# Moving q's scale, the folds, low parts and high parts in a decoder layer on eight cores

## The chip, the cores and the metric

One Trainium2 chip, all 8 cores, one launch. Each core computes 4 of the 32 sequences; nothing is exchanged between cores. The time is the device time in microseconds of the slowest core, from launch to end.

## The reference

One pre-norm decoder layer on x of 32 x 64 x 128, in float32:

```
x = x + attn(layernorm(x))          # linear attention: a state per head decays and takes in v k^T
x = x + xattn(layernorm(x), ctx)    # cross-attention, 16 heads of 8, rotary, causal and padding mask
x = x + ffn(layernorm(x))           # one shared and 8 routed experts of width 256, top 2 by sigmoid gate

q = rope(Q @ Wq.T); k = rope(K @ Wk.T); v = V @ Wv.T
attn = softmax(mask(q k^T / sqrt(8))); out = attn v; return out @ Wo.T + bo
h = silu(x @ We1) * (x @ We3); out = (shared + sum_e w_e * (h_e @ We2_e)) / 3
```

## The kernel before

Each core holds 256 tokens as two tiles of 128. The five engines each run one hand-written instruction list, and semaphores tie them together, so the order within a list is the order of execution: an instruction that waits holds everything behind it on its engine.

The steps around the change, in order of time:

- **Rotation of q.** TensorE multiplies by Wq (L659), VectorE rotates (`rotate`, L919 and L922). The second layer norm is not applied to x. Its centring is folded into Wq, and its division is folded into the softmax's scale: `q_scale` = (8 (var + eps))^(-1/2), made by GpSimd in three small instructions (L390, L393, L395) from VectorE's variance (`aggr_done[1]`) and a padding term.
- **Scores and softmax.** The 8 banks of scores are treated in five pieces (`PIECES`: tile 0 in two of two banks; tile 1 in one of two and two of one). For each piece VectorE takes the maximum (L943) and subtracts it (L948), ScalarE takes the exponential with `q_scale` as its scale (`exp_piece`, L498), TensorE turns the result (L688), ScalarE copies it out of PSUM (`turn_piece`, L503), and TensorE multiplies by the values (`values`, L699). The maximum and the shift don't need `q_scale`.
- **Row sums.** For pieces 0 to 2 (`FOLDED`) GpSimd first folds the 64 probabilities of a row in two steps to 16 (L402, L404), then VectorE sums (`sum_up`, L955). Pieces 3 and 4 are summed by VectorE alone (L958). Per tile VectorE inverts the sums (`invert`, L966) and copies each inverse to 8 columns (`widen`, L970). TensorE turns that (`spread_inv`, L707), ahead of the values of pieces 3 and 4 in its list, and VectorE multiplies (`divide`, L975).
- **Output and third norm.** TensorE makes the output product (L720), VectorE the statistics, GpSimd the power -1/2 (`inv_std`, L350), VectorE normalises (L983), TensorE turns (L557), ScalarE rounds x to a high part (`x_hi`, L526) and VectorE makes the low part (`low_part`, L988).
- **Feed-forward.** Products are made of high and low parts of x and of the weights (L760), two matrices for each of 9 experts. High parts of the weights are ScalarE's (`high_weights`, L478), low parts GpSimd's for experts 0 to 5 (`low_weights`, L372) and VectorE's, within the stage, for experts 6 to 8 (L1034). A low part waits for the high part of its expert. These parts need nothing from attention, and fill places in the lists of ScalarE and GpSimd.
- **Gate.** GpSimd's `gate_e` (L411) waits for `neg_logit` (L1049) of VectorE; the weights of the experts come from it.

TensorE's `keep_busy` (L545) issues products of zeros in some gaps.

Of the kernel before, what the change touches and what calls it, by code (L numbers as in the profile page):

```python
# [19 lines left out]
NT = TOK // 128  # L20
# [8 lines left out]
NX = SHARED + EXPERTS  # L29
# [16 lines left out]
            at_norm=1)  # L46


HIGH_EARLY = 1
LOW_EARLY, LOW_ROTATED, LOW_MIDDLE, LOW_BEFORE_NORM = 1, 2, 4, 6  # L50
DVE_LOWS = {3: 6, 4: 7, 5: 8}
W_LOADS = 3

# [15 lines left out]
def build(nc, a, out):  # L69
    ctx = ExitStack()  # L70
    with ctx:
# [3 lines left out]
        def sem(name):  # L75
            return ctx.enter_context(nc.semaphore(name))
# [210 lines left out]
        late_lo_ready = sem("late_lo_ready")  # L287
# [14 lines left out]
        def tile(j):  # L302
            return slice(128 * j, 128 * j + 128)

        def by_batch(ap):
            return ap.rearrange("q (b n) -> q b n", n=SEQ)

        def decay_rows(r):
            return retention[:, 2 * r:2 * r + 2].unsqueeze(2).unsqueeze(3).broadcast_to([128, 2, BATCH, SEQ - 1])
# [23 lines left out]
        @block.gpsimd  # L333
        def _(pool):

            pool.memset(zero[:, :], 0.0).then_inc(warm_ready, 1)
            pool.memset(neg_half[:, :], -0.5).then_inc(half_ready, 1)
            pool.memset(all_ones[:, :], 1.0).then_inc(ident_ready, 1)
            pool.wait_ge(ident_ready, 1)
            pool.affine_select(ident, all_ones[:, :], pattern=[[-1, 128]], compare_op=ALU.is_equal, fill=0.0, base=0,  # L340
                               channel_multiplier=1).then_inc(ident_ready, 1)
            pool.memset(euler[:, :], float(np.e)).then_inc(half_ready, 1)
            pool.memset(decay[:, :, :, 0:1], 0.0).then_inc(decay_zero, 1)
            pool.memset(vblk.ap(), 0.0).then_inc(vblk_zero, 1)
            pool.wait_ge(half_ready, 2)

            def inv_std(s, t):

                pool.wait_ge(var_done[s], t + 1)
                pool.tensor_tensor(rstd[s][:, t:t + 1], var_eps[s][:, t:t + 1], neg_half[:, :], ALU.pow).then_inc(rstd_done[s], 1)  # L350

            for t in range(NT):
                inv_std(0, t)


            pool.wait_ge(lam_step, 3)
            for r in range(POOL_DECAY):
                pool.tensor_copy(decay[:, 2 * r:2 * r + 2, :, 1:], decay_rows(r)).then_inc(decay_ready, 1)

            pool.wait_ge(loaded["small"], 16)  # L360
            for n, table in enumerate((rope_cos, rope_sin)):
                pool.wait_ge(k_raw_done, n + 1)
                pool.tensor_tensor(by_batch(k_parts[:, n]), by_batch(k_raw[:, n]), table.unsqueeze(1).broadcast_to([128, BATCH, SEQ]),
                                   ALU.mult).then_inc(k_part, 1)
            pool.wait_ge(k_part, 2)
            pool.tensor_tensor(k_rope[:, :], k_parts[:, 0], k_parts[:, 1], ALU.add).then_inc(k_rot, 1)

            def low_weights(experts):

                for e in experts:  # L370
                    pool.wait_ge(w_hi_ready, e + 2)
                    pool.tensor_tensor(w_in_lo[:, e], w_in[:, e], w_in_hi[:, e].bitcast(F32), ALU.subtract).then_inc(w_lo_ready, 1)  # L372


            pool.wait_ge(kq_out, 2)
            for r, part in POOL_READS:
                pool.wait_ge(state_done, r + 1)
                width = part.stop - part.start
                pool.tensor_tensor(prod[:, r, :, part], state[:, r, :, part],  # L379
                                   qT[:, part].unsqueeze(1).broadcast_to([128, 2, width]), ALU.mult).then_inc(pool_prod_done, 1)  # L380

            pool.wait_ge(w_hi_ready, 1)
            pool.tensor_tensor(wg_lo, wg, wg_hi.bitcast(F32), ALU.subtract).then_inc(w_lo_ready, 1)
            low_weights(range(LOW_EARLY))


            pool.wait_ge(q_rot, NT)
            low_weights(range(LOW_EARLY, LOW_ROTATED))
            pool.wait_ge(aggr_done[1], NT)
            pool.tensor_scalar(eps_hd[:, :], mean_var[1][:, :, 1], EPS, float(HD), ALU.add, ALU.mult).then_inc(scale_step, 1)  # L390
            pool.wait_ge(poison_ready, 1)
            pool.wait_ge(scale_step, 1)
            pool.tensor_tensor(var_eps[1][:, :], eps_hd[:, :], poison[:, :], ALU.add).then_inc(scale_step, 1)  # L393
            pool.wait_ge(scale_step, 2)
            pool.tensor_tensor(q_scale[:, :], var_eps[1][:, :], neg_half[:, :].broadcast_to([128, NT]), ALU.pow).then_inc(rstd_done[1], 1)  # L395
            low_weights(range(LOW_ROTATED, LOW_MIDDLE))


            for n in range(FOLDED):
                j, g0, g1 = PIECES[n]  # L400
                pool.wait_ge(probs_done, n + 1)
                pool.tensor_tensor(fold_2[:, n], probs[:, j, g0:g1, :, 0:SEQ // 2], probs[:, j, g0:g1, :, SEQ // 2:SEQ], ALU.add).then_inc(fold_done, 1)  # L402
                pool.wait_ge(fold_done, 2 * n + 1)
                pool.tensor_tensor(fold_4[:, n], fold_2[:, n, :, :, 0:SEQ // 4], fold_2[:, n, :, :, SEQ // 4:SEQ // 2], ALU.add).then_inc(fold_done, 1)  # L404
            low_weights(range(LOW_MIDDLE, LOW_BEFORE_NORM))

            for t in range(NT):
                inv_std(2, t)

            pool.wait_ge(neg_logit_done, 1)  # L410
            pool.tensor_tensor(gate_e.ap(), euler[:, :].unsqueeze(2).broadcast_to([128, NT, EXPERTS]), neg_logit.ap(), ALU.pow).then_inc(gate_exp, 1)  # L411

        @block.scalar
        def _(act):
# [60 lines left out]
            def high_weights(experts):  # L475
                for e in experts:
                    act.wait_ge(loaded_w_in[e // w_piece], 16)
                    act.activation(w_in_hi[:, e], w_in[:, e], ACT.Copy).then_inc(w_hi_ready, 1)  # L478

            act.activation(wg_hi, wg, ACT.Copy).then_inc(w_hi_ready, 1)  # L480
            high_weights(range(HIGH_EARLY))

# [4 lines left out]
            for t in range(NT):  # L487
                act.wait_ge(xT_done[1], t + 1)
                act.activation(x1_biased[:, tile(t)], xT[1][:, tile(t)], ACT.Identity, bias=bo).then_inc(biased_done, 1)
            high_weights(range(HIGH_EARLY, NX))  # L490


            def exp_piece(n):
# [6 lines left out]
            def turn_piece(n):  # L500
                j, g0, g1 = PIECES[n]
                act.wait_ge(probs_turned, n + 1)
                act.activation(probsT[:, j, g0:g1], turn_bank[n].rearrange("q (k e n) -> q k e n", k=2, e=SIDES)[:, 0:g1 - g0], ACT.Copy).then_inc(probsT_done, 1)  # L503

            def raw_values(j):
                act.wait_ge(av_mm, LAST_PIECE[j] + 1)
                act.activation(y_raw[:, tile(j)], y_bank[j], ACT.Copy).then_inc(y_raw_done, 1)
# [8 lines left out]
            exp_piece(4)  # L516
            turn_piece(3)
            turn_piece(4)
            for j in range(NT):
                raw_values(j)  # L520


            act.activation(table_ready[:, 1:2], neg_half[:, :], ACT.Silu)
            for t in range(NT):
                act.wait_ge(xn_turned[2], t + 1)
                act.activation(x_hi[:, tile(t)], xn_bank[2][t], ACT.Copy).then_inc(x_hi_done, 1)  # L526
# [11 lines left out]
        def _(pe):  # L538
# [231 lines left out]
            def first_hidden(dst):  # L770

                pe.wait_ge(x_hi_done, NT)
                for f in range(FCH):
                    part(dst, 0, 0, f, w_in_hi, x_hi, f == 0, False)
                    part(dst, 0, 0, f, w_in_lo, x_hi, False, False)
                pe.wait_ge(x_lo_done, NT)
                for f in range(FCH):
                    m = part(dst, 0, 0, f, w_in_hi, x_lo, False, True)
                m.then_inc(h1_mm, 1)
# [5 lines left out]
            gates(0)  # L785

            def up(e):
                if e < LOW_BEFORE_NORM:
                    pe.wait_ge(w_lo_ready, e + 2)
                else:  # L790
                    pe.wait_ge(late_lo_ready, e - LOW_BEFORE_NORM + 1)
                if e == 1:

                    pe.wait_ge(x_done[2], NT)
                if e >= 2:

                    pe.wait_ge(silu_done, e - 1)
                if e == 0:
                    first_hidden(h1_bank[0])
                    gates(1)  # L800
                else:
                    hidden(h1_bank[e % 2], e, 0, h1_mm)
                if e >= 2:
                    pe.wait_ge(hid_done, e - 1)
                hidden(h3_bank[e % 2], e, 1, h3_mm)
# [359 lines left out]
```

## Time and profile before

| | |
|---|---|
| time, median of 3 runs | 61.95 us (61.69 to 62.41) |
| the profiled execution | 62.17 us |
| its span, slowest core (core 5) | 60.2 us (all cores 59.0 to 60.2) |
| granted clock of TensorE | 1.0 on all eight cores |
| busy: TensorE, VectorE, ScalarE, GpSimd | 51.7, 40.3, 29.8, 26.6 us |
| chain of waits by engine | TensorE 56%, GpSimd 12%, DMA 10%, VectorE 9%, ScalarE 5% |

The span runs from the first to the last instruction of the core; the time of an execution is some 2 us more. Times in rows are microseconds from the span's start on core 5. In a timeline, a bracket behind a row gives how long the engine was idle ahead of it and what released it; "x2" stands for two instructions one behind the other, whose ends overlap the next one's start a little.

### The profile page before, as it was taken

To read this page: it belongs to the slowest core of one execution; us is meant where nothing else is said; L and a number is where in the kernel's file an instruction comes from. 1 tells how busy PE (TensorE), PEld (TensorE's weight loads), DVE (VectorE), ACT (ScalarE), POOL (GpSimd) and SP (SyncE) were. 2 spreads that over 40 slices of the span, in tenths; PEclk is the share of its full clock that TensorE was granted. 3 is DMA by queue.
4 is the path that set the end of the run, shared out by engine and by line. 5 is a ranking of instruction groups with operands and counts; after the bars stand their busy time and mean duration, and the time that the engine had idled before them with its cause. 6 is when DMAs were issued, how large, how long until landed. Compare 5 with 4: busy or idle time off the path is not lost.

```text
span 60.2 us, 1254 instructions; the slowest of 8 cores (59.0 to 60.2 us)
## 1 busy us (share of the span) xinstructions
PE 51.7 (86%) x447; PEld 41.0 (68%) x447; DVE 40.3 (67%) x110; ACT 29.8 (49%) x72; POOL 26.6 (44%) x42
## 2 busy tenths in 40 slices
PE   4997499986999989388959869999999999999940
PEld 1342187764798934157547339999999999999920
DVE  0745324999990499996495853559997968835750
ACT  0470360699997999999806534224033033032100
POOL 5607560099985457999999520891000000000000
DMA  0699998999999500000000000000000000000002
GB/s 0 162 144 223 282 277 273 324 314 323 302 292 341 201 6 5 5 0 0 11 0 0 0 0 0 0 0 0 0 11 0 0 0 0 0 0 0 0 13 74
DMA packets 1896, 5.39 MB, mean 90 GB/s; under 512 B 355, under 2 KB 1123, under 8 KB 1763
## 3 DMA queue, kind: packets, MB, share of 16 engines
q1 hardware_dynamic: 1597, 4.92, 26.8%
q10 hardware_dynamic: 294, 0.41, 3.4%
q8 instruction: 3, 0.05, 0.3%
q14 instruction: 2, 0.02, 0.1%
HBM read 5.20 MB, written 0.13 MB: 88 GB/s over the span
## 4 chain that ended last, share of the span: by engine, by line
PE 56%; POOL 12%; DMA 10%; DVE 9%; ACT 5%; issue 3%; SPq 1%; POOLq 0%
PE banks L760 22%; PE banks L821 13%; DMA wqkv<-in_wqkv 10%; PE banks L601 7%; POOL w_in_lo L372 6%; PE banks L587 3%; POOL fold L402 2%; ACT w_gamma L452 2%; POOL fold L404 2%; PE banks L562 1%; PE banks L699 1%; DVE q_parts L919 1%; PE banks L707 1%; PE banks L628 1%; POOL q_scale L395 1%
## 5 line engine op out<-in xcount | busy, mean ns | idle before, releaser
L535 ACT ACTIVATE silu<-banks 128x512 f32<-128x512 f32 x9 | 5.4, 600 | 14.0 <-PE banks L760 14.0
L760 PE MATMUL banks<-x_hi,w_in_hi 128*128 128x256 f32 x36 | 10.9, 303 | 0.0
L760 PE MATMUL banks<-x_hi,w_in_lo 128*128 128x256 f32 x36 | 10.1, 281 | 0.0
L760 PE MATMUL banks<-x_lo,w_in_hi 128*128 128x256 f32 x36 | 10.0, 282 | 0.0
L1029 DVE TENSOR_TENSOR hid<-banks,silu 128x512 f32<-128x512 f32 (+1 forms) x10 | 6.3, 635 | 5.0 <-ACT silu L535 3.7
L821 PE MATMUL banks<-w,hid 128*128 128x128 f32 x72 | 9.4, 275 | 0.0
L821 PEld LDWEIGHTS banks<-w,hid 128*128 128x128 f32 x72 | 8.8, 191 | 0.0
L372 POOL TENSOR_TENSOR w_in_lo<-w_in,w_in_hi 128x512 fp32r<-128x512 f32 x6 | 7.5, 1270 | 1.9 <-DVE q_rope L922 1.6
L545 PE MATMUL banks<-const-float32-0.0,zero 128*128 128x512 bf16 x22 | 7.5, 465 | 0.3 <-DVE stats L834 0.3
L760 PEld LDWEIGHTS banks<-x_hi,w_in_hi 128*128 128x128 f32 x36 | 6.8, 189 | 0.1
L760 PEld LDWEIGHTS banks<-x_hi,w_in_lo 128*128 128x128 f32 x36 | 6.8, 190 | 0.0
L760 PEld LDWEIGHTS banks<-x_lo,w_in_hi 128*128 128x128 f32 x36 | 6.7, 188 | 0.0
L545 PEld LDWEIGHTS banks<-const-float32-0.0,zero 128*128 128x128 bf16 x22 | 2.4, 118 | 4.2 <-issue 2.1
L1044 DVE SCALAR_TENSOR_TENSOR x<-banks,weight,x 128x128 f32<-128x128 f32 x16 | 4.9, 343 | 0.2
L478 ACT ACTIVATE w_in_hi<-w_in 128x512 fp32r<-128x512 f32 x9 | 4.9, 618 | 0.0
L411 POOL TENSOR_TENSOR gate_e<-euler,neg_logit 128x16 f32<-128x16 f32 x1 | 2.9, 2907 | 2.9 <-DVE neg_logit L1049 2.9
L601 PE MATMUL banks<-prod,w_gamma 128*128 128x128 f32 x32 | 4.1, 282 | 0.0
L601 PEld LDWEIGHTS banks<-prod,w_gamma 128*128 128x128 f32 x32 | 3.8, 191 | 0.5 <-POOL prod L379 0.4
L884 DVE TENSOR_TENSOR banks<-banks,kT 128x512 f32<-128x512 f32 x4 | 2.6, 684 | 1.9 <-PE banks L587 1.9
L688 PE MATMUL banks<-ident,probs 128*128 128x128 f32 x16 | 2.7, 290 | 1.4 <-ACT probs L498 1.4
L379 POOL TENSOR_TENSOR prod<-state,qT 128x512 f32<-128x512 f32 (+1 forms) x4 | 3.9, 1004 | 0.0
L896 DVE TENSOR_TENSOR_SCAN state<-decay,banks 128x512 f32<-128x512 f32 x3 | 3.6, 1213 | 0.0
(134 smaller groups left out, 95.7 us busy)
## 6 DMA issues: line engine op xcount, KB each, us to landing
w_in<-in_w_in SPq DMA_DIRECT2D x3, 768.0 KB, 10.3
w<-in_w SPq DMA_DIRECT2D x1, 1152.0 KB, 14.6
outp<-in_outp SPq DMA_DIRECT2D x1, 640.0 KB, 8.1
kv<-in_kv ACTq DMA_DIRECT2D x1, 320.0 KB, 6.6
cross<-in_cross SPq DMA_DIRECT2D x1, 224.0 KB, 6.6
wqkv<-in_wqkv SPq DMA_DIRECT2D x1, 192.0 KB, 6.1
x<-in_x SPq DMA_DIRECT2D x1, 128.0 KB, 3.0
out<-x SPq DMA_DIRECT2D x2, 64.0 KB, 1.6
```

What stands on the lines that cost most here:

```text
L372: pool.tensor_tensor(w_in_lo[:, e], w_in[:, e], w_in_hi[:, e].bitcast(F32), ALU.subtract).then_inc(w_lo_ready, 1)
L379: pool.tensor_tensor(prod[:, r, :, part], state[:, r, :, part], qT[:, part].unsqueeze(1).broadcast_to([128, 2, width]), ALU.mult).then_inc ...
L411: pool.tensor_tensor(gate_e.ap(), euler[:, :].unsqueeze(2).broadcast_to([128, NT, EXPERTS]), neg_logit.ap(), ALU.pow).then_inc(gate_exp, 1)
L478: act.activation(w_in_hi[:, e], w_in[:, e], ACT.Copy).then_inc(w_hi_ready, 1)
L535: act.activation(silu[:, e % 2], h1_bank[e % 2].rearrange("q (f n) -> q f n", f=FCH), ACT.Silu).then_inc(silu_done, 1)
L545: mm(dst, zero_bf, zeros, start=True, stop=True, skip_group_check=True)
L601: m = mm(attn_bank[t], w_gamma[:, 2 * r + i, :], prod[:, r, i, tile(t)], start=False, stop=(r == IP - 1 and i == 1), skip_group_check=True)
L760: return mm(dst[:, TOK * f:TOK * f + TOK], w[:, e, which, 128 * f:128 * f + 128], x_part[:, :], start=start, stop=stop, skip_group_check=True)
L821: m = mm(down_bank[e % 2][t], hid[:, e % 2, f, tile(t)], w2[:, e, f, :], start=(f == 0), stop=(f == FCH - 1), skip_group_check=True)
L896: dve.tensor_tensor_scan(out, decay[:, 2 * r:2 * r + 2].rearrange("q i b n -> q (i b n)"), pair_bank[r], 0.0, ALU.mult, ALU.add).then_inc( ...
L1029: dve.tensor_tensor(hid[:, e % 2, f], h3_bank[e % 2].rearrange("q (f n) -> q f n", f=FCH)[:, f], silu[:, e % 2, f], ALU.mult).then_inc(hid ...
L1044: dve.scalar_tensor_tensor(x[2][:, t, :], down_bank[e % 2][t], share, x[2][:, t, :], ALU.mult, ALU.add).then_inc(added, 1)
```

## The change

On GpSimd the low part of expert 1 no longer stands between q's rotation and q's scale. Behind the scale stands one low part (expert 1), where there were two (2 and 3); the folds follow, then low parts 2 and 3, then the third norm's `inv_std`, then low parts 4 and 5, which stood ahead of it, and then `gate_e`. On ScalarE four high parts (experts 1 to 4) stand ahead of the exponentials, where there were eight; 5 and 6 stand between the two `raw_values`, and 7 and 8 behind the table load for Silu, ahead of x_hi. TensorE's waits are renamed and keep their values.

```diff
-HIGH_EARLY = 1
-LOW_EARLY, LOW_ROTATED, LOW_MIDDLE, LOW_BEFORE_NORM = 1, 2, 4, 6
+HIGH_EARLY, HIGH_MIDDLE, HIGH_LATE = 1, 5, 7
+LOW_EARLY, LOW_MIDDLE, LOW_FOLDED, LOW_POOL = 1, 2, 4, 6
...
             pool.wait_ge(q_rot, NT)
-            low_weights(range(LOW_EARLY, LOW_ROTATED))
             pool.wait_ge(aggr_done[1], NT)
...
-            low_weights(range(LOW_ROTATED, LOW_MIDDLE))
+            low_weights(range(LOW_EARLY, LOW_MIDDLE))
...
-            low_weights(range(LOW_MIDDLE, LOW_BEFORE_NORM))
+            low_weights(range(LOW_MIDDLE, LOW_FOLDED))
 
             for t in range(NT):
                 inv_std(2, t)
+            low_weights(range(LOW_FOLDED, LOW_POOL))
...
-            high_weights(range(HIGH_EARLY, NX))
+            high_weights(range(HIGH_EARLY, HIGH_MIDDLE))
...
-            for j in range(NT):
-                raw_values(j)
+            raw_values(0)
+            high_weights(range(HIGH_MIDDLE, HIGH_LATE))
+            raw_values(1)
 
 
             act.activation(table_ready[:, 1:2], neg_half[:, :], ACT.Silu)
+            high_weights(range(HIGH_LATE, NX))
...
-                if e < LOW_BEFORE_NORM:
+                if e < LOW_POOL:
                     pe.wait_ge(w_lo_ready, e + 2)
                 else:
-                    pe.wait_ge(late_lo_ready, e - LOW_BEFORE_NORM + 1)
+                    pe.wait_ge(late_lo_ready, e - LOW_POOL + 1)
```

## Rows read from the trace of the kernel before

**Rows 1.** Chain of waits in order of time: start us, length us, what.

```profile
21.74 0.07 issue
21.81 1.27 POOL w_in_lo L372
...
24.49 2.47 POOL w_in_lo L372 x2
...
28.95 0.47 POOL fold L404
...
30.30 0.42 DVE inv_wide L970
...
36.30 0.96 PE banks L760 x6
```

**Rows 2.** TensorE's timeline: start us, length us, engine, line, operation [idle before, releaser].

```profile
25.31 1.27 PE L688 MATMUL banks<-ident,probs 128*128 128x128 f32 x8 [0.92 <-ACT probs L498]
...
30.76 0.49 PE L707 MATMUL banks<-ident,inv_wide 128*128 128x128 f32 x2 [0.72 <-DVE inv_wide L970]
```

**Rows 3.** Timeline of GpSimd (POOL), 23 to 41 us.

```profile
23.17 0.19 POOL L390 TENSOR_SCALAR eps_hd<-mean_var 128x2 f32<-128x2 f32 x1
...
26.92 0.73 POOL L402 TENSOR_TENSOR fold<-probs 128x256 f32<-128x256 f32 x1
...
30.17 0.46 POOL L404 TENSOR_TENSOR fold<-fold 128x128 f32<-128x128 f32 x1
30.59 2.50 POOL L372 TENSOR_TENSOR w_in_lo<-w_in,w_in_hi 128x512 fp32r<-128x512 f32 x2
33.76 1.20 POOL L350 TENSOR_TENSOR rstd<-var_eps,neg_half 128x1 f32<-128x1 f32 x2 [0.67 <-DVE var_eps L842]
37.88 2.91 POOL L411 TENSOR_TENSOR gate_e<-euler,neg_logit 128x16 f32<-128x16 f32 x1 [2.93 <-DVE neg_logit L1049]
```

**Rows 4.** Timeline of VectorE (DVE), 22 to 34 us.

```profile
22.05 0.30 DVE L838 BATCH_NORM_AGGREGATE mean_var<-stats 128x2 f32<-128x6 f32 x2
...
22.96 0.69 DVE L948 TENSOR_TENSOR probs<-banks,smax 128x512 f32<-128x512 f32 x1
...
24.28 0.69 DVE L948 TENSOR_TENSOR probs<-banks,smax 128x512 f32<-128x512 f32 x1
...
25.61 0.69 DVE L948 TENSOR_TENSOR probs<-banks,smax 128x512 f32<-128x512 f32 x1
...
27.46 0.42 DVE L948 TENSOR_TENSOR probs<-banks,smax 128x256 f32<-128x256 f32 x1
...
29.44 0.29 DVE L955 TENSOR_REDUCE row_sum<-fold 128x8 f32<-128x128 f32 x1 [0.94 <-POOL fold L404]
...
30.21 0.50 DVE L970 COPY inv_wide<-inv_sum 128x128 f32<-128x128 f32 x1
...
31.55 0.39 DVE L970 COPY inv_wide<-inv_sum 128x128 f32<-128x128 f32 x1
...
32.97 0.30 DVE L979 BATCH_NORM_STATS2 stats<-banks 128x6 f32<-128x128 f32 x1
```

**Rows 5.** Timeline of ScalarE (ACT), 20 to 36 us.

```profile
20.38 4.26 ACT L478 ACTIVATE w_in_hi<-w_in 128x512 fp32r<-128x512 f32 x8
24.55 1.32 ACT L498 ACTIVATE probs<-probs,q_scale 128x512 f32<-128x512 f32 x2
...
26.50 0.71 ACT L498 ACTIVATE probs<-probs,q_scale 128x512 f32<-128x512 f32 x1
...
32.11 0.28 ACT L507 ACTIVATE y_raw<-banks 128x128 f32<-128x128 f32 x1 [2.04 <-PE banks L699]
...
35.24 0.28 ACT L526 ACTIVATE x_hi<-banks 128x128 fp32r<-128x128 f32 x1 [1.34 <-PE banks L557]
```

**Rows 6.** Start of the program: GpSimd's last memset, then VectorE's copy.

```profile
1.53 0.95 POOL L344 MEMSET vblk<- 128x1024 f32 x1
...
1.93 0.69 DVE L853 COPY spread<-row_of 128x256 f32<-128x256 f32 x1
```

## The prediction

> **What bounds the kernel now.** I read the chain of waits first, since GpSimd and ScalarE are busy for less than half the span and their shares alone would say that nothing here matters. Between the rotation of q and the attention output the chain lies almost unbroken on GpSimd: a low part, q's scale, two more low parts, the folds, and from the fold of the second piece over VectorE's sums to the copy that widens the inverse sums [rows 1]. Then TensorE's timeline: it finishes the values of piece 2 and stands idle 0.72 us until that copy is there, and spreads the inverse at 30.76 [rows 2]. So 30.76 is the mark: what this stage gains is how much earlier `spread_inv(0)` starts. Everything behind it (values of pieces 3 and 4, the output product, the third norm, and from 36.30 on the feed-forward stage, where the chain is all TensorE's) follows at fixed distances as long as no other engine is late. Then the timelines of GpSimd, VectorE and ScalarE, to see what each could do sooner [rows 3 to 5].
>
> **GpSimd, q's scale.** The low part of expert 1 (1.27 us) leaves its place ahead of the scale. The scale's three instructions then wait for `aggr_done[1]`, which comes at 22.05 + 0.30 = 22.35 [rows 4]; GpSimd wakes 0.07 to 0.08 behind VectorE (the chain's step at 21.74), and from `eps_hd`'s start at 23.17 to the scale's end at 24.49 it is 1.32 [rows 1, 3]. Scale ready at 22.35 + 0.08 + 1.32 = 23.75 instead of 24.49: 0.74 earlier.
>
> **ScalarE, high parts.** Four of the eight high parts leave this place: at 4.26 / 8 = 0.53 each it is free at 20.38 + 4 x 0.53 = 22.5, not 24.64 [rows 5]. Both engines held the exponentials (24.49 and 24.55), so neither edit alone would move exponential 0; together it starts at 23.8, with its shifted scores there at 22.96 + 0.69 = 23.65. That reaches TensorE's first turns, but nothing behind them, for exponential 1 waits for the shift that ends at 24.97, and exponential 2 for the one that ends at 26.30 [rows 4, 5]. VectorE's five maxima and shifts run without a gap to 27.88 and nothing in the change makes them earlier. So exponential 2 starts at 26.32 to 26.38 against 26.50: ScalarE's later steps, and TensorE's turns and values behind them, gain only 0.12 to 0.18; I take 0.15. TensorE was done with piece 2's values at 30.76 - 0.72 = 30.04, so it is ready at 29.9 (29.7 if the inverse's product may start under the tail of the values before it).
>
> **GpSimd, the folds.** One low part (1.24) lies between scale and folds: first fold at 23.75 + 1.23, say 24.95. Each pair of folds takes (30.59 - 26.92) / 3 = 1.22 [rows 3]. The pairs begin at 24.95, 26.18 and 27.40; exponential 0 ends at 24.5, exponential 1 at 25.0 + 0.71 = 25.7, exponential 2 at 26.35 + 0.71 = 27.06, so none of them makes GpSimd wait. The third pair ends at 28.65 instead of 30.63, the second at 27.45 instead of 29.42: the folds gain 2.0, far more than can be used.
>
> **What is late next: VectorE and the copy.** VectorE is free of shifts at 27.88 and both sums of half 0 have their folds. The first sum starts at 27.8 to 27.9, the second 0.2 to 0.3 later, and from the second sum's start to that of the widening copy it is 30.21 - 29.44 = 0.77 [rows 4]: the copy is reached at 28.8 to 29.0. Its own price decides the result, and the rows show it in one situation only: GpSimd at work beside it. The same copy takes 0.50 once and 0.39 once; the first ends at 30.71, 0.12 after GpSimd's next instruction began (30.59), and the second ends at 31.94, with the two low parts' seam near 30.59 + 1.23 = 31.82, again 0.12 before [rows 3, 4]. At the start of the program a copy of 256 elements runs from 1.93 to 2.62 while GpSimd's memset ends at 2.48, 0.14 before [rows 6]. Three ends, each tied to the end of a GpSimd instruction, and two lengths for one shape: I read this as a copy that is held until the GpSimd instruction in progress is over, and then needs little. In the changed kernel GpSimd starts the low part of expert 2 at 28.63, just ahead of the copy's turn, and its seam with that of expert 3 is at 28.63 + 1.23 = 29.86. So the copy ends at 29.86 + 0.12 = 29.98, and the inverse is spread at 29.98 + 0.05 = 30.03, later than TensorE's 29.9. Gain 30.76 - 30.03 = 0.73.
> The Trainium skill (SBUF — State Buffer, Who interferes with whom) has such a rule: VectorE and GpSimd share one pair of SBUF ports under an exclusive lock, a copy in a two-port mode needs it, and whoever comes second blocks until the other's instruction is over. By that rule the sum is the one above; without it, it is the first rival below. The trace agrees with it in the three copies.
>
> **Cover for the rest.** Low parts 2 and 3 now run from 28.63 to 31.1, and the third norm's first `inv_std` waits for VectorE until 33.76 - 0.73 = 33.0 [rows 3]. Low parts 4 and 5 (2.50) now lie between the rstd and `gate_e`: 34.2 to 36.7, and `gate_e` could begin at 37.88 - 0.73 = 37.15; 0.4 of cover, and low part 4 is read only by the products of the fifth of nine experts. The waits of low parts on high parts are met (high 5 by 30.9, low 5 starts at 35.4). High parts 5 and 6 (1.07) go into ScalarE's idle ahead of `raw_values(1)`, which is 2.04 now and 2.04 - 0.73 + 0.15 = 1.46 then. High parts 7 and 8 (1.07) go behind the table load, into the 1.34 of idle ahead of x_hi, whose two ends move together: 0.27 stays [rows 5]. With that gone, each 0.1 more on ScalarE would cost 0.1 at the end. The constants of the semaphore waits in `up` keep their value of 6. No DMA is moved. The granted clock is 1.0 on every core, the 2.4 GHz level, across TensorE's pause of 0.92 us ahead of its first turn [rows 2], and the change makes no longer pause. Every moved instruction is taken at its old length: it does the same work, and only the copy's length differs between two runs of one shape.
>
> **Sum.** The profiled execution: 62.17 - 0.73 = 61.44. It lies 0.22 above the median of the runs shown, whose measure I keep: 61.95 - 0.73 = 61.22. About 1% (0.62 us) is what a measurement of this kernel can tell from no change.
>
> **Rivals.**
> (1) The copy isn't held. Then it ends by 29.4 at the latest, TensorE's own readiness rules, and the gain is 0.72 + 0.15 = 0.87, up to 1.2 if the product need not start from a standstill and runs under the values' tail: 60.75 to 61.1. For it: two lengths, 0.39 and 0.50, could be noise of a broadcast copy; and it also comes about if GpSimd is 0.15 to 0.3 later than I have it, so that the copy slips in before the low part. Against: the three ends. Chance 0.20.
> (2) Worse holding: with two low parts back to back the copy does not get in at the seam, but waits for both, to 31.15; the spread then comes at 31.2, 0.45 to 0.5 later than now: 62.4. Against: the second copy did get in at the seam. Chance 0.06.
> (3) Slower by the low parts 4 and 5. They now run just when VectorE normalises tile 1 and makes x's low parts; if those are held as the copy is, both `low_part` end only at 36.7 + 0.3 = 37.0, and the first feed-forward product, at 36.30 now [rows 1], comes at least 0.7 late: 62.7 to 62.9. It decides from the point where an instruction that reads PSUM is held too. Against: the statistics that read PSUM at 32.97 took 0.30 under a low part [rows 4, 3], and a shift at 24.28 took 0.69, like that at 22.96 with no low part beside it. Chance 0.05.
> (4) The change does only part of what it says: exponential 2 or a fold waits on something that I don't see, the gain is 0.1 to 0.5: 61.5 to 61.85. For it: some gaps that I count on are small (exponential 1 ends 0.4 ahead of its fold, x_hi has 0.27 on ScalarE). Against: the folds gain 2.0, of which only 0.7 is needed. Chance 0.12.
>
> **How the numbers follow.** The held copy has 0.57, with a gain of 0.6 to 0.85. The range takes in cases 1 and 4: 60.6 to 61.8. Leaving out (2), (3) and the outermost of (1) and (4) leaves out less than 2 in 10. Faster by over 1% needs a gain above 0.62: three quarters of the held case and nearly all of (1), 0.62. Slower by over 1%: (3) and a part of (2), 0.07. The rest, 0.31, is within 1%.
>
> **What would show it.** In the new trace: q_scale's end 1.4 behind the end of VectorE's aggregate; exponential 0 no longer against the high parts, exponential 2 right behind the third shift; the last fold about 1 us ahead of the copy's end; the first `inv_wide` copy lasting over 1 us with its end just behind the seam of two low parts, and the second held likewise to the end of low part 3; TensorE idle 0.1 to 0.3 ahead of L707's line. A first copy of 0.2 to 0.4 would be rival 1. x_hi still released by TensorE, not preceded at once by a high part. I am wrong if the copy's length doesn't depend on GpSimd, or if the high parts behind the table load reach x_hi.

## The result, and the profile after

The changed kernel is a little faster, by 1.2%: ratio 0.9884 to the kernel before, 95% interval 0.986 to 0.9907; medians 61.41 against 62.17 us over 12 runs each. Taken again on the chip beside other kernels it had 0.9811 (0.9764 to 0.9858) and 0.9882 (0.9851 to 0.9913).

The chain of waits of the changed kernel, core 5 (start us, length us, what), answers to [rows 1]:

```profile
27.41 0.42 DVE probs L950
27.83 0.40 DVE row_sum L957 x2
...
28.50 0.28 DVE row_sum L960
28.78 1.26 DVE inv_wide L972
...
30.09 0.49 PE banks L709 x2
...
35.62 0.94 PE banks L762 x6
```

GpSimd has left this stretch of the chain. VectorE carries it: its maxima and shifts to 27.83, then its sums, then a single step of 1.26 us, the copy that widens the inverse. What held the chain is now inside VectorE's row, and the reader finds it only by asking what GpSimd did at that time. GpSimd's timeline, against [rows 3]:

```profile
22.48 0.19 POOL L389 TENSOR_SCALAR eps_hd<-mean_var 128x2 f32<-128x2 f32 x1 [2.33 <-DVE mean_var L840]
...
25.00 0.73 POOL L401 TENSOR_TENSOR fold<-probs 128x256 f32<-128x256 f32 x1
...
28.25 0.47 POOL L403 TENSOR_TENSOR fold<-fold 128x128 f32<-128x128 f32 x1
28.68 2.50 POOL L372 TENSOR_TENSOR w_in_lo<-w_in,w_in_hi 128x512 fp32r<-128x512 f32 x2
...
34.24 2.51 POOL L372 TENSOR_TENSOR w_in_lo<-w_in,w_in_hi 128x512 fp32r<-128x512 f32 x2
37.18 2.91 POOL L411 TENSOR_TENSOR gate_e<-euler,neg_logit 128x16 f32<-128x16 f32 x1 [0.43 <-DVE neg_logit L1051]
```

VectorE's, against [rows 4]:

```profile
22.01 0.30 DVE L840 BATCH_NORM_AGGREGATE mean_var<-stats 128x2 f32<-128x6 f32 x2
...
25.56 0.69 DVE L950 TENSOR_TENSOR probs<-banks,smax 128x512 f32<-128x512 f32 x1
...
27.75 0.47 DVE L957 TENSOR_REDUCE row_sum<-fold 128x8 f32<-128x128 f32 x2
...
28.70 1.33 DVE L972 COPY inv_wide<-inv_sum 128x128 f32<-128x128 f32 x1
...
30.87 0.39 DVE L972 COPY inv_wide<-inv_sum 128x128 f32<-128x128 f32 x1
...
34.31 0.41 DVE L985 TENSOR_SCALAR xn<-banks,mean_var,rstd 128x128 f32<-128x128 f32 x1 [0.23 <-POOL rstd L350]
```

The copy of 128 elements starts at 28.70, 0.02 behind GpSimd's low part of expert 2, lasts 1.33 and ends at 30.03, 0.12 behind the seam of the two low parts (28.68 + 1.23 = 29.91). The same copy took 0.50 before. ScalarE's timeline, against [rows 5]:

```profile
23.83 0.72 ACT L498 ACTIVATE probs<-probs,q_scale 128x512 f32<-128x512 f32 x1 [1.31 <-POOL q_scale L394]
...
26.29 0.72 ACT L498 ACTIVATE probs<-probs,q_scale 128x512 f32<-128x512 f32 x1
...
34.56 0.28 ACT L528 ACTIVATE x_hi<-banks 128x128 fp32r<-128x128 f32 x1 [0.30 <-PE banks L559]
```

Exponential 0 no longer stands behind high parts but waits for the scale, exponential 2 starts 0.04 behind its shift (25.56 + 0.69 = 26.25), and the idle time ahead of x_hi has shrunk from 1.34 to 0.30. TensorE's, against [rows 2]:

```profile
29.19 0.64 PE L701 MATMUL banks<-probsT,vblk 128*32 128x64 f32 x16
30.09 0.49 PE L709 MATMUL banks<-ident,inv_wide 128*128 128x128 f32 x2 [0.26 <-DVE inv_wide L972]
```

It still waits for the copy, 0.26 instead of 0.72. But core 5 isn't every core. On core 2 of the same execution the same three steps are (VectorE, GpSimd, TensorE):

```profile
28.19 0.21 DVE L972 COPY inv_wide<-inv_sum 128x128 f32<-128x128 f32 x1
```

```profile
28.18 1.36 POOL L372 TENSOR_TENSOR w_in_lo<-w_in,w_in_hi 128x512 fp32r<-128x512 f32 x1
```

```profile
29.26 0.49 PE L709 MATMUL banks<-ident,inv_wide 128*128 128x128 f32 x2
```

Here the copy began within 0.01 us of the low part as well, and won: it took 0.21, the low part took 1.36 instead of 1.27, and TensorE did not wait. Three cores (0, 2, 6) look like this, five like core 5. Below, a core whose first copy was long is called held, one whose copy was short is called free.

**The mark used below.** The cores come to q's second rotation (`q_rope`) anywhere from 20.1 to 21.8 us, which scatters their spans by more than the effects sought. From the start of that rotation to the first `spread_inv` (L707, L709 after), however, all cores of the kernel before need the same: 9.32 to 9.36. This distance stands for each kernel, from the profile of each of the 8 cores.

| kernel | distance, us | first copy, us | ratio to before (95%) | median, before's |
|---|---|---|---|---|
| before | 9.32 to 9.36 | 0.50 | | |
| after | 5 cores 8.67 to 8.70, 3 cores 8.37 | 1.32 to 1.35, 0.21 | 0.9884 (0.986 to 0.9907) | 61.41, 62.17 |
| `after_again` | 3 at 8.69, 5 at 8.37 | 1.33, 0.21 | 0.9811 (0.9764 to 0.9858) | 61.2, 62.55 |
| `after_beside` | 8 at 8.69 | 1.32 to 1.35 | 0.9882 (0.9851 to 0.9913) | 61.43, 62.07 |
| `reduce_after` | 8 at 8.37 | 0.27 (a sum) | 0.9795 (0.9734 to 0.9856) | 60.85, 62.55 |
| `reduce_beside` | 8 at 8.37 | 0.27 (a sum) | 0.9827 (0.9792 to 0.9861) | 61.04, 62.07 |
| `pool_waits` | 8 at 8.37 | 0.21 | 0.9795 (0.9741 to 0.9849) | 61.19, 62.55 |
| `double_low` | 6 at 9.76, 2 at 8.37 | 2.40, 0.21 | 1.002 (0.9978 to 1.0061) | 62.51, 62.55 |
| `half_lows` | 8 at 8.37 | 3 at 0.79, 5 at 0.21 | 0.982 (0.9776 to 0.9864) | 61.06, 62.12 |
| `pool_alone` | 8 at 8.52 | 0.37 to 0.40 | 0.9867 (0.9834 to 0.99) | 61.25, 62.12 |
| `scalar_alone` | 8 at 9.33 to 9.35 | 0.50 | 1.0012 (0.9982 to 1.0043) | 62.16, 62.12 |
| `reduce_before` | 8 at 9.10 | 0.27 (a sum) | 0.9976 (0.9945 to 1.0006) | 61.97, 62.12 |
| `late_highs` | 6 at 8.68, 2 at 8.37 | 1.30, 0.21 | 0.9862 (0.9832 to 0.9892) | 61.29, 62.07 |
| `widen_first` | 8 at 8.37 | 0.26; the second 1.30 | 0.9875 (0.9839 to 0.9911) | 61.23, 62.14 |

Kernels with the same median of before ran on one chip and share its runs; each has 5 to 12 runs of its own. In some executions the cores of one die show a lower granted clock and the time is some per cent longer; the ratios leave these out, the medians don't, so the two differ a little.

The distance is carried through to the end. From the start of q's second rotation to the last instruction of the core it is 38.75 to 38.82 us on the cores of the kernel before, 38.11 to 38.19 on the held cores of the changed kernel and 37.79 to 37.84 on its free ones: some 0.65 and 0.97 less, as at the spread. This stretch is called the rest of the span below; it is far steadier than the times, since it leaves out when a core comes to the rotation.

### The profile page after: what moved, and what is told of

It is laid out like the page before. It is cut to its first block, busy times and chain, and to the rows that moved or that the text cites. A ratio compares the mean times of both kernels' runs of the same rounds, so it can differ in the third digit from the quotient of the medians.

```text
span 59.5 us, 1254 instructions; the slowest of 8 cores (58.3 to 59.5 us)
## 1 busy us (share of the span) xinstructions
PE 52.2 (88%) x447; PEld 41.2 (69%) x447; DVE 40.8 (68%) x110; ACT 29.9 (50%) x72; POOL 26.6 (45%) x42
## 4 chain that ended last, share of the span: by engine, by line
PE 57%; DVE 20%; DMA 10%; ACT 5%; issue 2%; SPq 1%
PE banks L762 22%; PE banks L823 14%; DMA wqkv<-in_wqkv 10%; PE banks L603 7%; DVE probs L950 5%; DVE smax L945 4%; PE banks L589 3%; DVE inv_wide L972 2%; ACT w_gamma L452 2%; PE banks L564 1%; PE banks L701 1%; DVE q_parts L921 1%; PE banks L709 1%; PE banks L630 1%; PE banks L661 1%
## 5 line engine op out<-in xcount | busy, mean ns | idle before, releaser
L547 PE MATMUL banks<-const-float32-0.0,zero 128*128 128x512 bf16 x22 | 8.2, 504 | 0.3 <-DVE stats L836 0.3
L498 ACT ACTIVATE probs<-probs,q_scale 128x512 f32<-128x512 f32 (+1 forms) x5 | 3.2, 633 | 1.8 <-POOL q_scale L394 1.3
L350 POOL TENSOR_TENSOR rstd<-var_eps,neg_half 128x1 f32<-128x1 f32 x4 | 2.2, 558 | 4.1 <-DVE var_eps L844 4.0
```

The lines of the kernel that those rows point to most:

```text
L498: act.activation(probs[:, j, g0:g1], probs[:, j, g0:g1], ACT.Exp, scale=q_scale[:, j:j + 1]).then_inc(probs_done, 1)
L547: mm(dst, zero_bf, zeros, start=True, stop=True, skip_group_check=True)
```

## The experiments

My theory: the copy is held while a GpSimd instruction is in progress. The rival: its length is its own (a broadcast operand), or any VectorE instruction there would be slow.

**The changed kernel as a measure, twice.** 

> The changed kernel once more, on the chip of the three kernels below, as their measure: a ratio of 0.986 to 0.991 to the kernel before. In its trace the first widening copy should again show two lengths over the eight cores: 1.3 us where GpSimd's low part had begun before it, 0.2 us where both began within 0.05 us of each other and the copy won.

> The changed kernel beside the next one on one chip. Ratio 0.986 to 0.991. By the first two traces of it, the spread of the inverse starts 8.69 us behind the start of q's second rotation (q_rope) on cores with the long copy and 8.37 us on the others, against 9.33 in the kernel before.

The two lengths showed again in the first, with five free cores instead of three. In the second all eight were held. So which cores are held is not fixed by the kernel. Nor is it fixed by the core: on the chip of the second, cores 0 and 2 were free in the nearly identical `late_highs`. The ratio of the first, 0.9811, lies outside the 0.986 to 0.991 expected, and the sum and the waiting GpSimd on the same chip came out below their ranges as well (both 0.9795); why the comparison is lower on that chip is open.

**The copy as a sum.**

```diff
-dve.tensor_copy(inv_wide[:, j], inv_sum[:, j, :].unsqueeze(2).broadcast_to([128, HEADS, HD])).then_inc(inv_widened, 1)
+dve.tensor_reduce(inv_wide[:, j], inv_sum[:, j, :].unsqueeze(2).unsqueeze(3).broadcast_to([128, HEADS, HD, 1]), AX.X, ALU.add).then_inc(inv_widened, 1)
```

> The changed kernel with the two widening copies written as sums over an axis of length 1, same values. Theory (the copy is held by the GpSimd instruction in progress, because it is a copy from SBUF to SBUF): a sum is not held, takes 0.3 to 0.4 us on every core, TensorE's own readiness rules, and the spread of the inverse starts 0.25 to 0.45 us earlier than in the changed kernel on the cores that had the long copy, nothing on the others: ratio 0.981 to 0.986. Rival (any VectorE instruction at this place is slowed, by GpSimd or by the broadcast operand): the sum takes over 1 us on most cores, ratio 0.988 as in the changed kernel.

> The changed kernel with the widening written as a sum, once more. Theory: 8.37 us from q_rope to the spread on all eight cores, and, since the slowest core usually is one with the long copy, 0.1 to 0.3 us less than the changed kernel beside it: ratio 0.982 to 0.986. Rival (the held cores are seldom the slowest, so freeing them is not seen in the time): the same ratio as the kernel beside it within 0.001.

VectorE, GpSimd, then TensorE, in the second of the two, slowest core:

```profile
28.49 0.27 DVE L972 TENSOR_REDUCE inv_wide<-inv_sum 128x128 f32<-128x128 f32 x1
...
29.60 0.29 DVE L972 TENSOR_REDUCE inv_wide<-inv_sum 128x128 f32<-128x128 f32 x1
```

```profile
28.49 2.50 POOL L372 TENSOR_TENSOR w_in_lo<-w_in,w_in_hi 128x512 fp32r<-128x512 f32 x2
```

```profile
28.99 0.64 PE L701 MATMUL banks<-probsT,vblk 128*32 128x64 f32 x16
29.56 0.49 PE L709 MATMUL banks<-ident,inv_wide 128*128 128x128 f32 x2
```

GpSimd's low part began at 28.49 here, in the same hundredth as the sum, and the sum took 0.27. It did so on all 16 cores of both runs, also where the low part had begun 0.02 to 0.03 earlier, a lead at which the copies were held. TensorE goes from the values to the spread without a wait. The rival falls: same operand, same place, same neighbour, and only the kind of instruction differs. In time it was 0.0016 and 0.0055 by the ratios below the changed kernel beside it, 0.1 and 0.34 us; the intervals of the ratios overlap, so a gain in time over the changed kernel is not shown by them. The rest of the span is 37.79 to 37.85 on all 16 cores, 0.3 less than on a held one.

**GpSimd made to wait.**

```diff
             for n in range(FOLDED):
...
+            pool.wait_ge(inv_widened, 1)
             low_weights(range(LOW_MIDDLE, LOW_FOLDED))
```

> The changed kernel, but GpSimd waits for the first widening copy before it starts the low part of expert 2. Theory: the copy finds GpSimd idle, takes 0.2 us on all cores, and the spread starts 0.25 to 0.45 us earlier on the cores that had the long copy; GpSimd's two low parts end 0.3 us later, at 31.5, which nothing waits for: ratio 0.981 to 0.986. Rival (the copy's length has another cause): copy of 1.3 us as before, and GpSimd 1.3 us later, so the third norm's inv_std comes near 33: ratio 0.988 or more.

VectorE, then GpSimd, slowest core:

```profile
28.67 0.21 DVE L973 COPY inv_wide<-inv_sum 128x128 f32<-128x128 f32 x1
```

```profile
28.96 1.27 POOL L372 TENSOR_TENSOR w_in_lo<-w_in,w_in_hi 128x512 fp32r<-128x512 f32 x1 [0.26 <-DVE inv_wide L973]
```

0.21 on all cores, distance 8.37: a copy that finds GpSimd idle needs 0.21. The low parts started 0.3 later, which cost nothing. The second copy, now inside a low part, took 0.59 and was not waited for.

**One instruction of twice the size, two of half.**

```diff
-            low_weights(range(LOW_MIDDLE, LOW_FOLDED))
...
+            both = slice(LOW_MIDDLE, LOW_FOLDED)
+            pool.tensor_tensor(w_in_lo[:, both], w_in[:, both], w_in_hi[:, both].bitcast(F32), ALU.subtract).then_inc(w_lo_ready, 2)
```

(What is left out here and in the next diff are the waits for the high parts, as in `low_weights`.)

> The changed kernel with the low parts of experts 2 and 3 as one GpSimd instruction of 2.5 us. Theory (held until the instruction in progress is over): the copy lasts 2.4 to 2.6 us on the cores where the low part begins first, ends near 31.2, and the spread starts 1.1 us later than in the changed kernel: ratio 1.003 to 1.008, no longer faster than before; on cores where the copy wins the race, it lasts 0.2. Rival (the copy's length is its own, or set by a share of bandwidth): 1.3 us as in the changed kernel, ratio 0.988.

```diff
-            low_weights(range(LOW_MIDDLE, LOW_FOLDED))
+            for e in range(LOW_MIDDLE, LOW_FOLDED):
...
+                pool.tensor_tensor(w_in_lo[:, e, 0], w_in[:, e, 0], w_in_hi[:, e, 0].bitcast(F32), ALU.subtract)
+                pool.tensor_tensor(w_in_lo[:, e, 1], w_in[:, e, 1], w_in_hi[:, e, 1].bitcast(F32), ALU.subtract).then_inc(w_lo_ready, 1)
```

> The changed kernel with the low parts of experts 2 and 3 as two GpSimd instructions of 0.65 us each. Theory: the copy is held to the end of the first half only, 0.6 to 0.75 us, ends near 29.4, TensorE's readiness rules: spread 0.25 to 0.45 us earlier than in the changed kernel where that had the long copy, ratio 0.981 to 0.986. Rival (length of its own): 1.3 us, 0.988.

The double one on core 5 (VectorE, GpSimd), then the halves on core 1:

```profile
28.26 2.41 DVE L974 COPY inv_wide<-inv_sum 128x128 f32<-128x128 f32 x1
...
31.51 0.23 DVE L974 COPY inv_wide<-inv_sum 128x128 f32<-128x128 f32 x1
```

```profile
28.24 2.35 POOL L406 TENSOR_TENSOR w_in_lo<-w_in,w_in_hi 128x1024 fp32r<-128x1024 f32 x1
```

```profile
28.21 0.79 DVE L975 COPY inv_wide<-inv_sum 128x128 f32<-128x128 f32 x1
```

```profile
28.19 0.72 POOL L406 TENSOR_TENSOR w_in_lo<-w_in,w_in_hi 128x256 fp32r<-128x256 f32 x1
28.87 0.73 POOL L407 TENSOR_TENSOR w_in_lo<-w_in,w_in_hi 128x256 fp32r<-128x256 f32 x1
```

The held copy's length follows GpSimd's instruction: 0.79, 1.33, 2.41 for 0.72, 1.27, 2.35, each 0.06 to 0.07 more. (0.79 is a little above the 0.6 to 0.75 expected.) So it is neither a length of its own nor a share of bandwidth. The second copy of the double kernel starts when GpSimd's instruction is long over (28.24 + 2.35 = 30.59) and takes 0.23. With the double instruction the gain of the change is gone: the ratio is 1.002, just under the 1.003 to 1.008 expected and not told from 1, and on the held cores the rest of the span is 0.4 longer than before the change. With the halves even a held copy ends ahead of TensorE.

**Each edit alone.**

> GpSimd's new order alone; ScalarE makes eight high parts ahead of the exponentials, as before. Exponentials as before (24.55), so the folds start at 25.3 and the third pair ends at 29.0. The copy's turn comes at 28.75, during the last fold, and by the theory it is held only to that fold's end, to 29.1. TensorE then rules: spread at 29.85 to 30.05, gain 0.7 to 0.9: ratio 0.986 to 0.989, as good as both edits together. Rival (both edits are needed, since both engines held the exponentials): little or nothing, 0.996 to 1.

> ScalarE's new places for the high parts alone; GpSimd's order as before. The scale still comes at 24.49, 0.05 us ahead of the present start of the exponentials, and the folds still wait for two low parts: ratio 0.998 to 1.001. Rival (ScalarE held the chain): up to 0.15 us, 0.9975.

VectorE's copy and GpSimd's next instruction with GpSimd's edit alone:

```profile
28.63 0.39 DVE L970 COPY inv_wide<-inv_sum 128x128 f32<-128x128 f32 x1
```

```profile
28.90 2.50 POOL L372 TENSOR_TENSOR w_in_lo<-w_in,w_in_hi 128x512 fp32r<-128x512 f32 x2
```

The copy met the last fold, was held only until that was over, and took 0.39; the low part behind the fold did not hold it. Distance 8.52, 0.15 over the free 8.37: this is what ScalarE's edit is worth, and only together with GpSimd's. But it also makes the folds 0.3 earlier (7.58 from q_rope to the low part without it, 7.28 with it) and so brings the low part beside the copy's start: a held core (8.69) is 0.17 worse off than with GpSimd's edit alone, a free one 0.15 better. In time the two (0.9867 and 0.9884) are not told apart. ScalarE's edit alone gave nothing, as expected.

**The sum in the kernel before.** The same edit of `widen`.

> The kernel before with the two widening copies as sums over an axis of length 1. Theory: in the kernel before the copy was held for 0.2 us by a fold (0.50 us where a free one takes 0.2); a sum of 0.3 us gains 0.15 to 0.2 us: ratio 0.9965 to 0.998. Rival: the length is that of a broadcast operand: 1.0.

Distance 9.10 instead of 9.34: 0.24, a little more than the 0.15 to 0.2 expected. So the first copy was held by a fold before the change as well. The rest of the span is shorter by as much, 38.51 to 38.54. The time moved the same way, 0.9976, but its interval holds 1.

**A third high part behind the table load.**

```diff
-HIGH_EARLY, HIGH_MIDDLE, HIGH_LATE = 1, 5, 7
+HIGH_EARLY, HIGH_MIDDLE, HIGH_LATE = 1, 5, 6
```

> The changed kernel with three high parts instead of two behind the table load of Silu. ScalarE stood idle 0.30 us ahead of x_hi in the changed kernel and a high part takes 0.53: x_hi should come 0.2 to 0.25 us late, with no idle time of ScalarE ahead of it, and all behind it too: 0.003 to 0.004 more in the ratio than the changed kernel. Rival (high parts there are covered whatever their number): x_hi at its old distance of 4.5 us behind the spread of the inverse.

ScalarE:

```profile
32.94 1.65 ACT L478 ACTIVATE w_in_hi<-w_in 128x512 fp32r<-128x512 f32 x3
34.49 0.26 ACT L528 ACTIVATE x_hi<-banks 128x128 fp32r<-128x128 f32 x1
35.01 0.28 ACT L528 ACTIVATE x_hi<-banks 128x128 fp32r<-128x128 f32 x1 [0.26 <-PE banks L559]
```

A miss on both sides. x_hi of tile 0 comes 4.60 behind the spread instead of 4.48, 0.12 late and not 0.2 to 0.25, since one activation starts 0.1 ahead of the end of the one before. And it costs nothing: x_hi of tile 1 is where it was (5.12 behind the spread, 5.11 in the changed kernel), and the feed-forward products wait for x_hi of both tiles. The rest of the span is that of the changed kernel, 38.11 to 38.13 on held cores and 37.79 to 37.80 on free ones, and the ratio, 0.9862, is no worse than the 0.9882 beside it.

**The copy one place earlier.**

```diff
             invert(0)
-            sum_up(3)
             widen(0)
+            sum_up(3)
```

> The changed kernel with the widening copy of half 0 moved ahead of the sum of piece 3 in VectorE's list. The copy's turn then comes 0.15 to 0.2 us sooner, ahead of the low part that held it. Theory (who starts first, wins): 0.2 us on all eight cores, spread 8.37 us behind q_rope on all, first tile's low part of expert 2 not delayed: ratio 0.981 to 0.986. Rival (the copy is held by the fold ahead of the low part and then loses its turn to the low part): 1.4 to 1.5 us, spread at 8.69 as in the changed kernel.

VectorE's two copies, then GpSimd, slowest core:

```profile
28.97 0.26 DVE L972 COPY inv_wide<-inv_sum 128x128 f32<-128x128 f32 x1
...
30.40 1.30 DVE L972 COPY inv_wide<-inv_sum 128x128 f32<-128x128 f32 x1
```

```profile
28.70 0.46 POOL L403 TENSOR_TENSOR fold<-fold 128x128 f32<-128x128 f32 x1
29.12 2.50 POOL L372 TENSOR_TENSOR w_in_lo<-w_in,w_in_hi 128x512 fp32r<-128x512 f32 x2
```

The first copy is held by the rest of the fold only (0.26) and wins on all eight cores, as expected. But the second one, which in the changed kernel began near the end of the low part of expert 3 and took 0.39, now begins 0.05 behind that low part's start (29.12 + 1.23 = 30.35) and is held for 1.30: x_hi comes at 12.95 behind q_rope, against 12.85 with both copies free and 13.17 with the first held. A third of the 0.32 is given back: the rest of the span is 37.88 to 37.94, between that of free and held cores. The ratio, 0.9875, missed the 0.981 to 0.986 expected and is not told from the changed kernel's.

No kernel here is shown to be faster than the one with the sum; in both its measurements its ratio is below that of the changed kernel beside it, and its interval below 1.

## Why the prediction was right, and where not

- **The sum.** 0.73 forecast; the ratio 0.9884 makes 0.72 of 62.17. That these agree to 0.01 is in part luck: by the distance it is 0.65 on held cores and 0.97 on free ones, so no core gained 0.73, and the other two measurements make 1.2 (0.9811) and 0.73 (0.9882). The median was 61.41 where 61.22 was forecast, because that of the kernel before was 62.17 over 12 runs and not 61.95.
- **The held copy.** The step that decided the size was read right, out of three rows of the kernel before: on the held cores the copy ended at 30.03 where 29.98 was forecast, and the spread came at 30.09 where 30.03 was. Counted from q's second rotation (21.44 before, 21.40 after) both are 0.1 late, since GpSimd was 0.09 late with the low part; that is the 0.65 instead of 0.73. The runs with half, whole and double instructions and with the sum turn that reading into something shown. The rule of the Trainium skill (SBUF — State Buffer, Who interferes with whom) is that, of a copy in a two-port mode and a GpSimd instruction, the one that issues second is blocked until the other is over, and that a `tensor_reduce` never contends. The runs agree with it: held copies of 0.79, 1.33 and 2.41 us, sums of 0.27 to 0.29.
- **The order at that place was not as sure as I had it.** I put the low part at 28.63 and the copy's turn at 28.8 to 29.0, a lead of 0.2 to 0.4, and gave the free copy a chance of 0.20 as a case of its own. This is the term that was mis-sized: the lead was 0.02 (28.68 and 28.70), and free and held copies came side by side in one execution. Two small errors made it so: GpSimd started on the scale 0.17 behind VectorE's aggregate, not 0.08 (1.49 to the scale's end, not 1.40), and VectorE came 0.1 sooner than the near end of its range.
- **ScalarE.** Exponential 2 started 0.04 behind its shift (26.29) and 0.17 earlier by the mark: within 0.12 to 0.18. The value taken, 0.15, is what the run without ScalarE's edit lacks.
- **TensorE's readiness.** Forecast 29.9, or 29.7 where the spread may run under the values' tail. Free cores show 8.37, 29.77 on core 5's clock (21.40 + 8.37), in the middle: in the run with the sum the spread starts at 29.56, 0.07 ahead of the end of the values (28.99 + 0.64). Rival 1's gain of 0.87 to 1.2 was 0.97.
- **Cover.** `gate_e` was idle 0.43 ahead of its start where 0.4 was forecast, ScalarE 0.30 ahead of x_hi where 0.27 was. But that each 0.1 beyond it would cost 0.1 at the end was wrong: with three high parts x_hi of tile 0 came 0.12 late and the core's last instruction did not, since the first product waits for tile 1 as well.
- **Rivals.** (1) took place on three of eight cores. (2) did not: in every run the copy came in at the first seam. (3) did not: tile 1's normalisation took 0.41 beside low part 4, and x's low parts 0.29 as before. (4) did not.

## What to carry to other kernels

When a short VectorE copy between SBUF tiles has two lengths in one trace, look at what GpSimd runs beside it: here such a copy hid a wait for GpSimd with no semaphore, and a reordering that freed one wait brought it under a longer GpSimd instruction. What helped here was to write it as an operation that isn't held (the sum), or to keep GpSimd's instructions near it short; only shifting the order moved the collision to the next copy. Compare fixed distances core by core: 0.3 us was plain there, and hardly told from noise in the total.

## What I had not expected of the hardware

- A race: in the changed kernel and in `late_highs`, `half_lows` and `double_low` the copy's recorded start lay between 0.01 us ahead of that of GpSimd's instruction and 0.05 behind it. It won up to 0.02 behind (0.21 us, and the GpSimd instruction 0.07 to 0.1 longer) and lost from 0.01 to 0.05 behind, so between 0.01 and 0.02 the recorded starts don't tell who wins. The number of cores where it won was 3, 5 and 0 of 8 in three profiled executions of one kernel.
- GpSimd took 0.17 us from VectorE's last aggregate to `eps_hd` after a wait of 2.33, against 0.07 to 0.08 in [rows 1]. Why is open.
- The sum over an axis of length 1 took 0.27 to 0.29 in all 48 cases (three runs, 8 cores, two halves), against 0.21 for a free copy: 0.06 to 0.08 is the price of not being held.
